# Attention over 16 heads: the second turned score product issued behind the turns of the outputs, the value sums copied from PSUM by ScalarE

**Profile.** One profiled execution on the slowest core, in us unless ns is written; L12 is line 12 of the kernel. 1 busy time (PEld: TensorE's weight loads), 2 busy tenths in 40 slices (PEclk: granted clock), 3 DMA queues, 4 the chain that ended last, 5 costly groups with the idle time before them and its releaser, 6 DMA issues. The chain is left out here.

```text
span 1222.8 us, 31365 instructions
## 1 busy us (share of the span) xinstructions
PE 1046.9 (86%) x10844; PEld 639.0 (52%) x10845; DVE 804.9 (66%) x1536; ACT 616.5 (50%) x1108; POOL 382.7 (31%) x509
## 2 busy tenths in 40 slices
PE   5487786998959999979789999999987799999596
PEld 2255676884525555547535555445544455555242
DVE  8744233443678888847767666776666888896255
ACT  4612232442626666653265555666535466666264
POOL 2153577663064444452040000000000344445011
PEclk9688798999869999989889999999988799999798
DMA  8579633543833333242000000000017333331002
GB/s 285 200 253 284 200 105 107 159 116 85 275 106 92 92 95 103 62 142 67 1 1 1 1 0 0 0 0 0 0 73 246 97 87 96 95 93 47 0 1 69
DMA packets 166612, 114.19 MB, mean 93 GB/s; under 512 B 15732, under 2 KB 160382, under 8 KB 166546
## 3 DMA queue, kind: packets, MB, share of 16 engines
q1 hardware_dynamic: 161938, 104.40, 28.3%
q0 software_dynamic: 4608, 8.93, 2.2%
HBM read 77.04 MB, written 37.29 MB: 94 GB/s over the span
## 5 line engine op out<-in xcount | busy, mean ns | idle before, releaser
L1686 DVE TENSOR_REDUCE at_mx<-banks 128x12 f32<-128x1536 f32 x128 | 224.1, 1757 | 34.4 <-PE banks L1538 31.7
L1670 ACT ACTIVATE at_p<-banks 128x512 f32<-128x512 f32 x384 | 211.7, 597 | 65.6 <-PE banks L1553 62.4
L1493 POOL TENSOR_SCALAR_AFFINE_SELECT at_p<-at_p 128x512 f32<-128x512 f32 x256 | 162.3, 635 | 199.8 <-ACT at_p L1670 199.1
L1553 PE MATMUL banks<-at_qbl,at_kst 128*128 128x512 f16 x384 | 138.8, 393 | 4.8 <-ACT at_p L1670 4.7
L1484 POOL COPY at_va<-v_all 128x256 f32 (+1 forms) x32 | 12.7, 396 | 312.7 <-PEq L1512 312.7
L1950 PE MATMUL banks<-f_h_hi,w_hi_h 128*128 128x512 f16 x256 | 97.0, 379 | 0.0
L1951 PE MATMUL banks<-f_h_lo,w_hi_h 128*128 128x512 f16 x256 | 97.0, 379 | 0.0
L1952 PE MATMUL banks<-f_h_hi,w_lo_h 128*128 128x512 f16 x256 | 97.0, 379 | 0.0
L1563 PE MATMUL banks<-at_p,at_va 128*32 128x256 f32 x1024 | 84.9, 389 | 13.6 <-POOL at_p L1493 8.3
L486 POOL DMA_INDIRECT expert_outs<-ex_x_lo,rows_back_to x80 | 80.1, 1001 | 43.7 <-issue 28.3
L475 POOL DMA_INDIRECT expert_rows<-xn_tok,slot x64 | 65.4, 1021 | 84.0 <-DVE slot L1040 42.5
(11 more groups left out here) (411 smaller groups left out, 2335.1 us busy)
## 6 DMA issues: line engine op xcount, KB each, us to landing
xnT<-kernel_padded SPq DMA_DIRECT2D x8, 1024.0 KB, 8.0
at_qst<-at_q_stacked SPq DMA_DIRECT2D x32, 256.0 KB, 3.0
at_ksc<-at_k_stacked SPq DMA_DIRECT2D x32, 256.0 KB, 3.3
at_kst<-at_k_stacked SPq DMA_DIRECT2D x32, 256.0 KB, 2.8
at_qbl<-at_q_stacked SPq DMA_DIRECT2D x128, 64.0 KB, 1.9
expert_rows<-ex_h_sb SPq DMA_DIRECT2D x1, 5760.0 KB, 17.9
gate_up_then_rows<-expert_rows SPq DMA_DIRECT2D x20, 260.0 KB, 3.3
ssm_powers<-kernel_padded SPq DMA_DIRECT2D x4, 1024.0 KB
```

What stands on the lines that cost most here:

```text
L1493: pool.affine_select(out=blk, in_=blk, compare_op=ALU.is_ge, fill=0.0, base=0, pattern=[[0, 4], [1, P]], channel_multiplier=-1).then_inc(p ...
L1553: pe.matmul(o, kst[m][:, g, kt * P:kt * P + P], qbl[m][:, g, :, qt * P:qt * P + P], start=True, stop=True).then_inc(t_mm, 1)
L1670: act.activation(dst, k.ps[:, turn_bank(old, g * 3 + n), :].rearrange("p (j q) -> p j q", j=4), ACT.Exp, scale=scale).then_inc(p_ready, 1)
L1686: dve.tensor_reduce(mx[:, :, g * 4:g * 4 + 4].rearrange("p n j -> p j n"), k.ps[:, score_banks(batch, g), 0:3 * P].rearrange("p j (n t) -> ...
```

**Old kernel.**

- median of 3 runs: 1226.37 us (1225.62 to 1227.77)
- profiled execution: 1224.53 us, its span 1222.8 us
- busy share of the span: PE 86%, DVE 66%, ACT 50%, POOL 31%
- first and last reduction of the maxima (L1686): 340.9 and 1113.1 us, 128 in all, 1757 ns each
- exponentials (L1670): 384 of 597 ns, 65.6 us idle before them
- mask (L1493): 256 of 635 ns
- copy of the value sums (L1695): 128 of 419 ns on DVE
- layer 3, 1030 to 1050 us: of 20 us busy: PE 19.19, DVE 18.01, ACT 12.24, POOL 8.86; granted clock 1.00

**Reference program.**

```python
def _L3_attn_ref(x, Wq, Wk, Wv, Wo):
    q, k, v = (proj(Wq), proj(Wk), proj(Wv))          # [16, 16 heads, 256, 8]
    scores = jnp.einsum('bhsd,bhtd->bhst', q, k)
    mask = jnp.triu(jnp.ones((S, S), dtype=bool), k=1)
    scores = jnp.where(mask, -jnp.inf, scores)
    attn = jax.nn.softmax(scores / sqrt(D), axis=-1)
    out = jnp.einsum('bhst,bhtd->bhsd', attn, v)
    out = out.transpose(0, 2, 1, 3).reshape(B, S, E)
    return jnp.einsum('bse,fe->bsf', out, Wo)
```

**Modification.** TensorE issues turned block 1 of `old` behind the turn for `done` (the turns of the value sums, or of the normalized outputs at `g` = 3; behind the turn of the maxima at `g` = 0) and ahead of `values`. The copy of the value sums moves from VectorE to ScalarE, where it stands between the exponentials of blocks 1 and 2; in steps without `old` it stands alone. The first counts of `cx_ready` are given by ScalarE.

```diff
@@ TensorE, step
                     if old is not None and (not ahead or g == 0):
                         scores_T(old, g, 0)
-                        scores_T(old, g, 1)
                         if ahead:
+                            scores_T(old, g, 1)
                             scores_T(old, g, 2)
...
-                    if done is not None:
-                        if g == 0:
-                            values(done, NG - 1)
-                        elif g < 3:
-                            turn_values(done, g - 1, mid is not None)
-                        else:
-                            turn_back(done)
+                    if done is not None and 0 < g < 3:
+                        turn_values(done, g - 1, mid is not None)
+                    if done is not None and g == 3:
+                        turn_back(done)
+                    if old is not None and not ahead:
+                        scores_T(old, g, 1)
+                    if done is not None and g == 0:
+                        values(done, NG - 1)
                     if old is not None:
                         if g:
                             values(old, g - 1)
@@ ScalarE
+            act.sem_inc(cx_ready, 2)
...
+            def copy_values(batch, g):
+                b = b_of(batch)
+                act.wait_ge(pv_mm, NG + 1 + b * NG + g + 1)
+                if g == 0:
+                    act.wait_ge(ct_mm, b * 2 + 1)
+                act.activation(cx[:, batch[1], g, :], k.ps[:, PV_B, 0:SEQ], ACT.Copy).then_inc(cx_ready, 1)
...
-                    if old is not None:
+                    def value_sums():
+                        if g == 0 and done is not None:
+                            copy_values(done, NG - 1)
+                        if g and old is not None:
+                            copy_values(old, g - 1)
+
+                    if old is None:
+                        value_sums()
+                    else:
                         b = b_of(old)
                         for n, (qt, kt) in enumerate(BLK):
+                            if n == 2:
+                                value_sums()
                             act.wait_ge(t_mm, 13 + b * 12 + g * 3 + n + 1)
@@ VectorE
-            dve.sem_inc(cx_ready, 2)
...
-            def copy_values(batch, g):
-                b = b_of(batch)
-                dve.wait_ge(pv_mm, NG + 1 + b * NG + g + 1)
-                if g == 0:
-                    dve.wait_ge(ct_mm, b * 2 + 1)
-                dve.tensor_copy(cx[:, batch[1], g, :], k.ps[:, PV_B, 0:SEQ]).then_inc(cx_ready, 1)
...
-                    if done is not None:
-                        if g == 0:
-                            copy_values(done, NG - 1)
-                        elif g < 3:
-                            normalize(done, g - 1)
+                    if done is not None and 0 < g < 3:
+                        normalize(done, g - 1)
...
-                    if old is not None and g > 0:
-                        copy_values(old, g - 1)
```

**Effect.** Run time went up by 1.0%.

| | before | after |
|---|---|---|
| median of 10 runs | 1227.28 us (1223.99 to 1233.4) | 1240.69 us (1236.13 to 1242.81) |
| ratio to before, 95% interval | | 1.010 (1.0078 to 1.0122) |
| profiled execution | 1224.53 us, span 1222.8 us | 1242.42 us, span 1240.7 us |

A forecast was written before the change was run, and what follows sets the result against it. The prediction took a ring across four engines, 2.76 us a group, to bound steady attention. It summed 10 us in steady steps, less 2 us for earlier turns, plus 1 us in closing steps, to +9 us: 1235 us, range 1220 to 1245 us.

The forecast's parts named there:

- the steady slot is set by a ring, value sums, block 2, exponential, mask and value sums again, of 2.76 us: Steady attention: a dependency loop across four engines sets each group's time at 2.76 us, for 128 groups in both attentions.
- the copy moves the exponential of block 2 by about 0.1 us in every slot: Steady steps: ScalarE's 0.38 us copy delays block 2's exponential about 0.1 us per group, 10 us over about 104 groups.
- a little more: At g = 0 of a step: delay above about 0.1 us, as ScalarE also has the maxima to copy; no size given.
- the turns come earlier, 0.1 us a step: Step's end: VectorE, relieved of 0.42 us a group, does residual add and turn of maxima earlier; 2 us saved in all.
- plus 1 us in the closing steps, where ScalarE sets the pace: Closing steps, with no new sequence entering: ScalarE sets the pace and the change adds 1 us in all.
- The strongest way to the other side: Steady steps: copy nearly free in ScalarE's 0.89 us idle, steps 0.3 to 0.4 us shorter, 1216 us; chance of faster 0.27.

**Why the prediction was right in its time and wrong in where the time lies.**

**The main cause.** The kernel went from 1227.28 to 1240.69 us, ratio 1.010 (1.0078 to 1.0122), for the larger part because ScalarE's copy of the value sums stands ahead of the exponential of block 2 in the three closing steps of each attention, where no new sequence enters. There it ties ScalarE, which had run ahead of the value sums, into a chain: exponential of block 2, mask, value sums, copy, exponential of block 2 of the next group. Value sums follow each other there every 2.73 us, where it was 2.75, 2.04, 2.00 and 1.55 us for the four groups of a step, and six closing intervals cost 11.3 of the 16.1 us that both attentions lost in the profiled executions. The other 4.8 us lie in 24 steady steps. With the copy behind that exponential in the closing steps alone, and the same work on ScalarE, the three closing steps of 11.1, 10.9 and 8.3 to 8.6 us fell to 9.4, 8.5 and 7.3 to 7.9 us, where they had been 9.1, 8.3 and 7.4 us, and the kernel took 1229.86 us (1.0039 of before, 1.0022 to 1.0056). With VectorE making the closing copies it took 1229.68 us (1.0035, 1.0019 to 1.0051).

**The forecast as a whole: 1235 us, slower, within 1220 to 1245 us.** The direction and the range held; the medians lie 13.4 us apart where the forecast had 9 us. The sum behind it was 10 us in steady steps, less 2 us, plus 1 us in closing steps. The trace has 4.8 us in steady steps and 11.3 us in closing ones. The steady part was 3 us too high and the closing part 10 us too low, so the errors offset each other in part, and the range held because it reached 10 us above the sum. That is luck.

**The step "the steady slot is set by a ring, value sums, block 2, exponential, mask and value sums again, of 2.76 us" was right for three slots of four.** A slot is the stretch from the value sums of one group to those of the next. Before the change three of them took 2.77 us, but the one that holds the first turns of the finished sequence took 3.01 us: there TensorE came to the value sums straight from the turns, without idle time. In the changed kernel TensorE waits 0.28 us and 0.42 us for the mask ahead of two of the four value sums of a step, 0.34 us ahead of a third in every second step, and not at all ahead of the fourth.

**The step "the copy moves the exponential of block 2 by about 0.1 us in every slot" was mis-sized.** The forecast took the copy's whole 0.38 us as a delay. The exponential starts 0.28 us after the copy does, so in one slot it began 1.25 us behind the value sums, against 1.24 us before, and that slot kept its 2.77 us. The Trainium skill, in "ScalarE: Activation LUTs", section "What ACT_TABLE_LOAD costs", says that ACTIVATEs back to back overlap by about 93 ns; the trace agrees, with 0.38 - 0.28 = 0.10 us. The slot in front of it grew from 2.77 to 2.85 us. Its copy starts 1.05 us behind the value sums and not 0.97 us. It is the one copy in four that waits for a second semaphore. In the 24 looped steps the trace has a register operation of 37 ns for this wait, behind the end of the value sums; in the steps that are written out ahead of and behind the loop it has a semaphore instruction of 17 ns instead, ahead of the value sums, and there this copy starts 0.95 to 0.97 us behind them, like the others. So the register form of the wait fits as the cause of the 0.08 us, but no run took it away. The slot that holds the first turns grew by 0.14 us against the kernel with TensorE's new order alone (2.97 against 2.83 us); ScalarE there has the maxima to copy as well, as the forecast said with "a little more", and its copy of the sums starts 1.21 us behind them. With TensorE's order as before, the copies alone made a steady step 0.22 us longer (11.53 against 11.31 us), where the forecast had counted about 0.4 us for them; with both parts of the change it grew by 0.14 us (11.45 us), where the forecast came to about 0.3 us.

**The step "the turns come earlier, 0.1 us a step" was right in size by luck, and had the wrong source.** The forecast drew it from VectorE, which has less to do, and held that what TensorE's order saves is not in the ring. But with TensorE's order alone, the copies still on VectorE, the step went from 11.31 to 11.22 us. It gains 0.18 us in the slot that had been set by TensorE and not by the ring (3.01 to 2.83 us), and loses 0.09 us in the last, where block 1 now stands between the turn of the maxima and the value sums; whether that is the reason is open, as the copies alone, with the old order, lose as much in that slot. That kernel took 1225.36 us (1.0001, 0.9984 to 1.0017): about 2 us were gained in steady steps, and given back in one long step per attention and in the first closing step (9.51 against 9.14 us).

**The step that failed was "plus 1 us in the closing steps, where ScalarE sets the pace".** The forecast priced the work of the copies there, and not the wait they bring. Before, ScalarE ran nine exponentials on end, 4.51 us, ahead of the value sums. After, the copy in its queue makes it wait for the value sums of the group before, and so for GpSimd's mask and TensorE: 0.86 us of idle time before a copy. The term measured 11.3 us and not 1 us.

**The strongest way to the other side, that the copy fits into 0.89 us of idle ScalarE, was true in small part.** In one slot of four the copy moved the exponential by only 0.01 us. VectorE's freed 0.42 us a group mostly became waiting: its idle time before the maxima went from 34.4 to 69.8 us. What it was worth by itself no run shows, as each kernel that freed VectorE also loaded ScalarE. The Trainium skill, in "Perfetto Trace Analysis", section "Optimizing Scalar/DVE Operations", says that some work may be moved to ScalarE if VectorE is saturated. VectorE was busy 18.01 of 20 us in steady steps, but it isn't part of the ring that set three slots of four. Moving the copies alone, with TensorE's order as before, gave 1243.19 us (1.012, 1.0085 to 1.0155).

**What moved the steady steps is only partly settled.** With the copy behind block 2 in every step the slot that had grown to 2.85 us went back to 2.76 us, but the first slot grew from 2.97 to 3.15 us, as the turns of the finished sequence waited for their last copy, and the kernel took 1232.14 us (1.0068, 1.0047 to 1.0088). Either place on ScalarE holds up something that VectorE's copy did not. The last slot of a step is 0.09 us longer in every changed kernel, and why is open. Open is also why the load of the keys came late in one step of one or both attentions in five of the six changed kernels; the long step is worth 0.3 to 1.3 us each time. The profile before and that with all copies behind block 2 have no such wait, and with one profiled execution of each kernel it is not shown that the change brings it.

**What to carry to other kernels.**

An instruction that is moved to an idle engine brings its waits into that engine's queue, and everything behind it waits too: ask not only whether its 0.38 us fit into a gap, but what the instructions behind it had been free to run ahead of. Look at the opening and closing stages by themselves, since there an engine may run ahead that is tied in the steady state; six closing intervals cost more than twice what 24 steady ones did. If such a copy has to move, try it behind the work that doesn't depend on it, and check who waits for the copy itself: in the closing steps that place gave back nearly all of the loss, in the steady steps it lost in one slot (0.18 us) more than it gained in another (0.09 us).

**What the runs showed of the hardware.**

ScalarE starts the next instruction 0.28 us after the start of a 128x256 copy from PSUM that takes 0.38 us, in steady and in closing steps (1043.78 and 1044.06, 1143.66 and 1143.94). For the exponential right behind it the 0.28 us counted, not the 0.38 us.

In the loop, where a second wait of the copy has a register operation of 37 ns, the copy started 1.05 us behind the value sums, and in the written-out steps, with a semaphore instruction of 17 ns in its place, 0.95 to 0.97 us.
